# Six copy buffers, six score buffers and a written-out order of TensorE's work in a top-p graph mixing kernel

### Which function is being tuned?

```python
def _top_p_attention(X, W1, W2, W3):            # N = 4096 nodes, d = 128
    q = X @ W1.T @ W2.T
    k = X @ W3.T
    probs = softmax(q @ k.T)
    # per row: keep the largest entries until their sum reaches 0.9
    keep_sorted = cs - sp < TOP_P
    ...
    A = probs * mask
    return A / maximum(A.sum(-1, keepdims=True), 1e-12)

h = relu(layernorm(x))
R = adj + eye(N);  R = R / R.sum(-1, keepdims=True)
Xf = Xa = h;  Z = 0
for n in range(2):                              # two steps
    A = _top_p_attention(Xa, W1, W2, W3)
    Xf = R @ Xf
    Xa = A @ Xa
    Z = Z + Xf @ U1[n].T + Xa @ U2[n].T
out = x + layernorm(h + Z) * gain + shift
```

### Which lines change?

The ring e shrinks from seven to six buffers, and the buffers pt grow from two to six. TensorE transposes four units in the logits run, and then stays four units ahead of the products. The last eight adjacency chunks of a pair of row tiles move to the next slot: three into its logits run, five right behind it. The other 24 stay in their slot. VectorE scales that pair of row tiles in the next slot, behind the evacuations and before the window, where it did so between the window search and the mask. ScalarE's copies move: two ahead of the first exponential, two between the exponentials, all 16 ahead of the last two counting passes.

```diff
+    TAIL_RX = 8
...
-    RING = 7
+    RING = 6
+    NPT = 6
...
-        pt = [sb(f"pt{i}", [P, 512]) for i in range(2)]
+        pt = [sb(f"pt{i}", [P, 512]) for i in range(NPT)]
...
         def rx_units(p):
             p += 1
-            return [2 * p, 2 * p + 1] if p < FILL else [p + FILL] if p + FILL < PAIRS else []
+            if not 0 <= p < PAIRS - FILL:
+                return []
+            return [2 * p, 2 * p + 1] if p < FILL else [p + FILL]
...                                              # ScalarE, transposed(n): n copies
-                        if idx >= 2:
-                            act.wait_ge(tiles_used, idx - 1)
-                        a_(pt[i % 2][:], aux[i % 2][:], ACT.Copy).then_inc(tiles_copied, 1)
+                        if idx >= NPT:
+                            act.wait_ge(tiles_used, idx - NPT + 1)
+                        a_(pt[idx % NPT][:], aux[i % 2][:], ACT.Copy).then_inc(tiles_copied, 1)
...
                 if p + 1 < PAIRS:
+                    transposed(2)
                     exp(s, p + 1, 0)
+                    transposed(2)
                     exp(s, p + 1, 1)
-                    transposed(3)
+                    transposed(5)
                     act.wait_ge(t0_ready, gp + 1)
                     below(s, p + 1, 0, 0)
                     transposed(1)
                     act.drain()
                     below(s, p + 1, 1, 0).then_inc(g0_ready, 1)
-                    transposed(2)
+                    transposed(1)
                     act.drain()
                     shortfall(s, p + 1, 0)
                     transposed(1)
                     act.drain()
                     shortfall(s, p + 1, 1).then_inc(f_ready, 1)
-                    transposed(5)
+                    transposed(4)
                     act.drain()
                     act.wait_ge(t1_ready, gp + 1)
                     below(s, p + 1, 0, 1)
-                    transposed(1)
                     act.drain()
                     below(s, p + 1, 1, 1).then_inc(g1_ready, 1)
...                                              # VectorE
-            def settled(s, pr, reg, between):
+            def settled(s, pr, reg):
                 window_search(pr % 3)
-                between()
                 v_.tensor_copy(DONE, OK)
...
                 if p >= 2:
                     attended(s, p - 2)
+                if rx_units(p - 1):
+                    scaled(s, rx_units(p - 1)[-1])
                 if len(units) == 2:
                     scaled(s, units[0])
-                def between():
-                    if units:
-                        scaled(s, units[-1])
...                                              # TensorE, slot
-                rx = [(r, c) for r in rx_units(p) for c in range(ACH)]
+                rx = [(r, c) for r in rx_units(p - 1) for c in range(ACH)][-TAIL_RX:]
+                rx += [(r, c) for r in rx_units(p) for c in range(ACH)][:-TAIL_RX]
...
                 if p + 1 < PAIRS:
-                    for i in range(2 * NCH):
-                        logits(s, p + 1, i)
-                        if i > 0:
-                            propagated(1)
-                for n in range(16 if behind else 0):
-                    transposes(s, p - 1, n)
-                    propagated(2)
-                    if n > 0:
-                        attend(s, p - 1, n - 1)
-                if behind:
-                    attend(s, p - 1, 15)
-                propagated(len(rx))
+                    logits(s, p + 1, 0)
+                    logits(s, p + 1, 1)
+                    transposed(0, 1)
+                    logits(s, p + 1, 2)
+                    propagated(1)
+                    logits(s, p + 1, 3)
+                    transposed(2)
+                    logits(s, p + 1, 4)
+                    transposed(3)
+                    logits(s, p + 1, 5)
+                    propagated(1)
+                    logits(s, p + 1, 6)
+                    propagated(1)
+                    logits(s, p + 1, 7)
+                else:
+                    transposed(0, 1, 2, 3)
+                propagated(TAIL_RX - 3)
+                for n in range(16):
+                    attended(n)
+                    if n + 4 < 16:
+                        transposed(n + 4)
+                    propagated(len(rx) // (16 - n))
```

More of the change, by code:

```diff
@@ L133, in top_p_graph_mix @@
         fw = [DE, D]
-        x_fin, h2, sq, fin_src = e[1], e[2], e[3], e[4]
-        FT = [e[5][:, 512 * a:512 * (a + 1)] for a in range(4)]
+        x_fin, h2, sq, fin_src = e[4], e[5], e[0], e[1]
+        FT = [e[2][:, 512 * a:512 * (a + 1)] for a in range(4)]
         fin_w = k_hi[:].bitcast(f32)
@@ L709, in slot @@
                     window(s, p, 1)
-                    settled(s, p, reg, between)
+                    settled(s, p, reg)
                     mask(s, p)
-                else:
-                    between()
             def features_again():
@@ L870, in attend @@
                 pe.wait_ge(tiles_copied, units_before(s, pr) + n + 1)
+                buf = pt[(units_before(s, pr) + n) % NPT]
                 for j in range(4):
                     t = 4 * q + j
-                    last = mm(pv[:, DE * v:DE * v + D + 1], pt[q % 2][:, P * j:P * (j + 1)],
+                    last = mm(pv[:, DE * v:DE * v + D + 1], buf[:, P * j:P * (j + 1)],
                               row_tile(srcE[s], t, D + 1), start=t == 0, stop=t == T - 1)
@@ L886, in propagated, with transposed, attended @@
                     del rx[:n]
-                if p + 1 < PAIRS:
-                    for i in range(2 * NCH):
-                        logits(s, p + 1, i)
-                        if i > 0:
-                            propagated(1)
-                for n in range(16 if behind else 0):
-                    transposes(s, p - 1, n)
-                    propagated(2)
-                    if n > 0:
-                        attend(s, p - 1, n - 1)
-                if behind:
-                    attend(s, p - 1, 15)
-                propagated(len(rx))
+                def transposed(*units):
+                    for n in units if behind else ():
+                        transposes(s, p - 1, n)
+                def attended(*units):
+                    for n in units if behind else ():
+                        attend(s, p - 1, n)
+                if p + 1 < PAIRS:
+                    logits(s, p + 1, 0)
[20 more added lines that the diff above has]
+                    propagated(len(rx) // (16 - n))
             for s in range(STEPS):
```

### Where does the old version spend its time?

The page is one execution under the profiler, slowest core; times in us unless marked ns, Lnnn a source line. Parts: engine busy times, 40 slices in busy tenths (PEclk is TensorE's granted clock), DMA queues, the critical chain, the costliest instruction groups (busy, mean ns, idle before and its releaser), DMA issues.

```text
span 2690.0 us, 39068 instructions
## 1 busy us (share of the span) xinstructions
PE 1787.0 (66%) x11872; PEld 1549.7 (58%) x11872; DVE 1966.8 (73%) x4994; ACT 1291.7 (48%) x1090; POOL 1133.0 (42%) x2528
## 2 busy tenths in 40 slices
PE   4766777777777732667578577773777777725737
PEld 1556666766666631556446566662776666614736
DVE  5367777777777778787455777777777777787777
ACT  2445555555555521565245455551555555515512
POOL 0253555555555520554015355552455554515502
PEclk9887888888888876888799788986888888968869
DMA  1442222221221200100035122220222222100101
GB/s 44 118 135 62 62 58 63 67 60 59 63 60 56 64 28 20 33 1 1 13 90 167 52 65 66 65 66 18 62 66 66 65 66 66 58 0 1 40 30 32
DMA packets 160128, 148.35 MB, mean 55 GB/s; under 512 B 17280, under 2 KB 157824, under 8 KB 159872
## 3 DMA queue, kind: packets, MB, share of 16 engines
q1 hardware_dynamic: 159872, 145.49, 18.5%
HBM read 141.23 MB, written 4.19 MB: 54 GB/s over the span
## 4 chain that ended last, share of the span: by engine, by line
issue 51%; POOLq 41%; POOL 3%; DVE 3%; PE 1%; DVEq 1%; ACT 0%
POOLq L211 39%; POOL stats L231 2%; POOLq L233 1%; PE pv L873 1%; DVE win L530 0%; POOLq L336 0%; POOL stats L258 0%; POOL stats L257 0%; POOLq L324 0%; DVE cand L533 0%; POOL stats L323 0%; POOL stats L334 0%; PE lg L926 0%; PE aux L862 0%; DVEq L459 0%
## 5 line engine op out<-in xcount | busy, mean ns | idle before, releaser
L389 ACT ACTIVATE junk<-e,stats 128x4096 uint8<-128x4096 f32 x128 | 474.8, 3709 | 244.6 <-POOL stats L231 237.0
L380 ACT ACTIVATE e<-e,stats 128x4096 f32<-128x4096 f32 x64 | 237.4, 3709 | 625.5 <-DVE stats L518 625.5
L873 PE MATMUL pv<-xaE,pt 128*128 128x129 f32 x2048 | 333.9, 316 | 229.8 <-ACT pt L413 225.2
L873 PE MATMUL pv<-hE,pt 128*128 128x129 f32 x2048 | 331.1, 314 | 229.6 <-ACT pt L413 225.2
L413 ACT ACTIVATE pt<-aux 128x512 f32<-128x512 f32 x512 | 290.2, 589 | 387.4 <-PE aux L862 379.6
L873 PEld LDWEIGHTS pv<-xaE,pt 128*128 128x128 f32 x2048 | 302.5, 227 | 249.2 <-ACT pt L413 188.2
L873 PEld LDWEIGHTS pv<-hE,pt 128*128 128x128 f32 x2048 | 300.0, 225 | 248.3 <-ACT pt L413 190.7
L533 DVE MAX8 cand<-win 128x8 f32<-128x256 f32 x1152 | 405.1, 413 | 21.6 <-issue 0.4
L862 PE MATMUL aux<-ident,e 128*128 128x128 f32 x2048 | 352.1, 302 | 59.7 <-DVE e L686 59.7
L530 DVE SCALAR_TENSOR_TENSOR win<-e,sm 128x1024 f32<-128x1024 f32 x288 | 369.9, 1285 | 22.6 <-issue 0.9
L831 PE MATMUL lg<-k_hi,q 128*128 128x512 f16 x512 | 210.1, 410 | 253.6 <-DVE e L511 251.5
(11 more groups left out here) (214 smaller groups left out, 2140.2 us busy)
## 6 DMA issues: line engine op xcount, KB each, us to landing
s_ring<-in_adj_t SPq DMA_DIRECT2D x1024, 128.0 KB, 2.1
xf_rows<-rx_pair SPq DMA_DIRECT2D x16, 128.0 KB, 2.1
e<-xf_rows SPq DMA_DIRECT2D x1, 2048.0 KB, 8.2
out<-e SPq DMA_DIRECT2D x8, 256.0 KB, 2.3
k_hi<-in_u_t SPq DMA_DIRECT2D x4, 64.0 KB, 3.9
win<-in_w_tt SPq DMA_DIRECT2D x2, 64.0 KB, 2.9
ident<-in_ident SPq DMA_DIRECT2D x1, 64.0 KB, 9.5
win<-in_w_t SPq DMA_DIRECT2D x2, 32.0 KB, 2.8
```

The source lines that it names most:

```text
L380: last = a_(buf[:], buf[:], ACT.Exp, bias=m["negm"][:, v:v + 1], scale=LS, accum_out=m["z"][:, v:v + 1])
L389: return a_(junk[:], ring(s, 2 * pr + v)[:], ACT.Sign, bias=m[f"t{n}"][:, v:v + 1], scale=-1.0, accum_out=m[f"g{n}"][:, v:v + 1])
L873: last = mm(pv[:, DE * v:DE * v + D + 1], pt[q % 2][:, P * j:P * (j + 1)], row_tile(srcE[s], t, D + 1), start=t == 0, stop=t == T - 1)
```

### What were the times without the change?

| | before |
|---|---|
| time, median of three (lowest to highest) | 2684.62 us (2682.46 to 2693.09) |
| profiled execution: time, span | 2691.85 us, 2690.0 us |
| VectorE busy | 1966.8 us (73%) |
| TensorE matmul busy | 1787.0 us (66%) |
| ScalarE busy | 1291.7 us (48%) |
| GpSimd busy | 1133.0 us (42%) |
| mean granted clock of TensorE | 0.839 of full speed |

### What was expected?

The prediction took VectorE to set the pace, idling for TensorE's last adjacency chunk; 173 us, less 24, plus about 10, made a gain of 160 us, so 2525 us, range 2485 to 2590 with 8 in 10.

### Did it help?

Faster: a run takes 6.9% less time than it did.

The changed kernel took 2502.47 us (median of four, 2496.09 to 2504.49) against 2688.03 us for the kernel before in the same comparison: a ratio of 0.9306, 95% interval 0.9278 to 0.9334. The profiled executions took 2496.09 us after and 2691.85 us before; their spans are 2494.3 and 2690.0 us. The spans differ by 195.7 us and the medians by 185.6 us, because the execution profiled after was the fastest of its four and the one before lay above its median; sums taken from the two traces overstate the gain by about 10 us.

What follows compares the result with a forecast made beforehand.

Steps and rivals of the forecast that it cites:

- VectorE sets the pace, and 24 slots lose about 7.2 us each: 173 us.: VectorE's wait before scaling, ahead of the mask, leaves the path in 24 slots of about 7.2 us: 173 us gained.
- About 1 us a slot lost to the five chunks behind the logits run: 24 us.: Waiting on the five adjacency chunks behind the logits run takes about 1 us a slot, 24 us, off the gain.
- About 10 us from the ends of the steps.: At the ends of the steps copies and products now overlap, adding about 10 us to the gain.
- The filling slots stay as they are.: Three waits of each step, in slots -1 and 0 where two pairs of row tiles bound TensorE, were expected to stay.
- The prediction's 160 us: The predicted total gain: 173 us from 24 slots, less 24 us for chunk waits, plus about 10 us at step ends.
- The wait goes because the scaling moves to the next slot.: Scaling moves behind the next slot's evacuations, its eight chunks in or right behind the logits run; the wait leaves the path.
- TensorE is late because two copy buffers tie its products, and the chunks threaded between them, to the copies.: Ahead of the mask, two copy buffers tie TensorE's products and chunks to ScalarE's copies; VectorE idles 7.60 us.
- The chain of ScalarE and GpSimd bounds the gain next.: Its last counting pass ends 60.0 us after evacuations began; in a 62 us slot, stretching would cost a few microseconds.
- The smaller ring costs nothing.: The smaller ring should cost nothing, as the buffers reused are those of pairs transposed a slot earlier.

### Why was the prediction right, and where a step of it was off?

The main cause of the gain: VectorE, which sets the pace, no longer waits ahead of the mask for the last adjacency chunk. In the kernel before, that wait was 209.3 us over the 24 slots with one pair of row tiles (311.9 us in all, less 102.6 in the filling slots -1 and 0, which have two pairs each). It was there because TensorE's stream put the last chunks behind products that wait for copies, and ScalarE makes those copies between its counting passes. In one slot of the kernel before (from the mask at 545.68 to the mask at 614.69 us), TensorE stood 3.31, 4.57 and 1.88 us for copies ahead of its last chunk; these are the last two of these waits and the chunk:

```profile
586.14 2.09 PE L873 MATMUL pv<-hE,pt 128*128 128x129 f32 x8 [4.57 <-ACT pt L413]
...
599.72 1.16 PE L873 MATMUL pv<-hE,pt 128*128 128x129 f32 x8 [1.88 <-ACT pt L413]
...
607.83 0.61 PE L845 MATMUL sacc<-hE,s_ring 128*128 128x129 f32 x4
```

VectorE was ready for the scaling at 600.88 and waited 7.60 us for that chunk, until 608.48.

The run that shows the cause best changed one number of the kernel before: TensorE worked three chunks to each unit of transposes and products, where it had worked two. The wait went to zero in the 24 slots, and the time from 2688.58 to 2545.76 us, 142.8 us less. The whole change gained 185.6 us.

The rest of the gain lies at the end of the slot. With the chunk wait gone and the old order of copies, TensorE's last products are late for the next logits. VectorE's wait for logits was 111.0 us with only the chunks made early and 151.4 us with only the scaling moved to the next slot, against 49.0 us after the whole change and 43.0 us before (two long waits in the filling slots are left out, 33.6 us with the scaling moved and 33.0 us after the change). What took this second wait away is the new order as a whole: TensorE four units ahead, copy buffers to hold them, a ring of six, the rearranged logits run, and all copies ahead of the last two counting passes. With that order, the early chunks and the scaling in its old place, the kernel took 2499.93 us where the early chunks alone gave 2545.76 us (ratios to the kernel before of 0.9298 and 0.9468, with intervals well apart). Which part of the order does it was not separated, but for the number of copy buffers.

Point by point:

- *VectorE sets the pace, and 24 slots lose about 7.2 us each: 173 us.* The mechanism held; the size was off. The 7.2 us came from the difference of two single slots, and the one with adjacency work had a wait of 7.60 us, among the shortest. The waits view had 209.3 us for the same 24 slots, 8.7 us a slot, and all of it went.
- *About 1 us a slot lost to the five chunks behind the logits run: 24 us.* This was the other mis-sized term. Beside the long waits of the filling slots (75.1 of 76.9 us), 1.8 us of waits for the adjacency product are left, and these too are for the filling slots' pairs; the 24 single pairs have none.
- *About 10 us from the ends of the steps.* VectorE's waits for TensorE's products fell from 32.2 to 19.9 us, but those for GpSimd's thresholds rose from 17.8 to 28.3 us: 1.8 us won in sum.
- *The filling slots stay as they are.* They did, with 108.1 us of waits against 102.6.
- Put together: 207.5 us from the chunk wait, plus 1.8, less 5.5 in the filling slots and 6.0 for logits elsewhere, is 197.8 us; the profiled spans differ by 195.7 us and the medians by 185.6 us. The prediction's 160 us was low because its two largest terms were both too careful, by 36 and 22 us; the other terms came out about 20 us worse than it had them and took part of that back.
- *The wait goes because the scaling moves to the next slot.* This step was right about what the change does and wrong about what is needed. With the scaling moved alone the kernel gained only 97.6 us, as part of the wait turned into one for logits; with the scaling in its old place and the chunks early, the new order reached 2499.93 us. The sum of the prediction did not depend on which of the two removes the wait, so the time alone could not tell them apart.
- *TensorE is late because two copy buffers tie its products, and the chunks threaded between them, to the copies.* The tie to the copies is in the rows above: without the 9.76 us of waits for copies, the last chunk would have come at about 598 (an estimate, 607.83 less 9.76), ahead of VectorE at 600.88. But the chunk wait needs no more buffers to go: with two buffers and three chunks a unit it was gone. The buffers matter for the new order: the changed kernel took 2657.95 us with two, 2504.77 us with four, 2502.47 us with six.
- *The chain of ScalarE and GpSimd bounds the gain next.* It was not reached: VectorE waited for GpSimd's thresholds three times in the whole run after, and 26.3 of these 28.3 us lie in slots without adjacency work.
- *The smaller ring costs nothing.* After the change no evacuation waits for transposes; the evacuations' waits for another engine name logits only. A ring of six was not run alone.

The Trainium skill, in Perfetto Trace Analysis under Optimization Strategy, says that the same gap repeating on the engine that should be saturated can mean too little SBUF or PSUM for the next tile, and names the buffer count. Here the gap ahead of the mask repeated in 24 slots, and it went with all buffers as before, by the place of the chunks alone.

### What carries over to other kernels?

Where work of low urgency is threaded through an in-order engine's stream to fill its gaps, check what its consumer needs last, and keep it ahead of the instructions that wait for a busy engine; changing one number here brought 142.8 of 185.6 us. Once a wait is gone, look for the next place where the same late engine is met: moving only the consumer brought 97.6 us, about half of the gain, and left a longer wait for logits. A producer that runs ahead needs the buffers to do it: with TensorE four units ahead, four copy buffers were as good as six, and with two most of the gain was lost; three were not run.

### What did the runs show of the hardware?

TensorE's clock falls behind a gap at the start of the logits run, and the new order makes that gap longer. In steady slots TensorE now finishes two logits chunks and two units of transposes, and then waits until VectorE has ended the mask and evacuated a chunk. The windows view of the changed kernel (length, busy time of TensorE, of its weight loads, VectorE, ScalarE and GpSimd, granted clock, DMA share, GB/s) shows the stretch that holds this gap and the logits run right behind it; the last row is another slot, where the gap was 1.60 us:

```profile
506.35:511.70 5.35, 1.04 (x9) 0.80 (x8) 5.17 (x4) 1.08 (x2) 4.75 (x5) 0.89 0.01 4
511.70:517.23 5.53, 5.53 (x17) 3.20 (x18) 3.26 (x5) 0.00 (x0) 3.73 (x14) 0.50 0.09 24
447.50:453.00 5.50, 3.90 (x25) 2.46 (x23) 5.24 (x6) 1.08 (x2) 4.28 (x9) 1.00 0.14 46
```

```profile
511.70 0.61 PE L829 MATMUL lg<-k_hi,q 128*128 128x512 f16 x1 [4.31 <-DVE e L516]
```

Behind a gap of 4.31 us the granted clock was 0.50, the 1.2 GHz level, and a logits matmul took 0.63 us where it takes 0.38 us at 1.00, the 2.4 GHz level. VectorE then waited 0.93 and 1.33 us for the third and fourth logits chunk. Behind the gap of 1.60 us the clock stayed at 1.00, and VectorE's evacuations of that slot show no wait over 0.2 us. The kernel before had such gaps too, most of them shorter:

```profile
556.03 0.39 PE L831 MATMUL lg<-k_hi,q 128*128 128x512 f16 x1 [2.60 <-DVE e L511]
```

Behind this one TensorE ran on at 1.00 for 0.9 us and then at 0.50 from 556.91 to 559.47, and VectorE waited 1.33 us for the fourth chunk. So both kernels have slow logits behind such a gap; in these two slots they set in sooner and last longer in the changed one (5.53 against 2.56 us). The Trainium skill, in TensorE: Matmul & The Clock Gate under HAM oscillation, describes waits for DMA that throttle the array so that the next burst starts slow. The waits here are for VectorE, and the slow logits behind the 4.31 us agree.
